# Mixing layers: values collected four dimensions at a time on array quarters, lora products in pairs, and the recurrence as a stage of its own

**Profile.** One profiled execution on the slowest core, in us unless ns is written; L12 is line 12 of the kernel. 1 busy time (PEld: TensorE's weight loads), 2 busy tenths in 40 slices (PEclk: granted clock), 3 DMA queues, 4 the chain that ended last, 5 costly groups with the idle time before them and its releaser, 6 DMA issues.

```text
span 1660.6 us, 36309 instructions
## 1 busy us (share of the span) xinstructions
PE 1554.8 (94%) x15629; PEld 1326.2 (80%) x15629; DVE 996.0 (60%) x1702; ACT 747.6 (45%) x1354; POOL 384.4 (23%) x453
## 2 busy tenths in 40 slices
PE   7798999999888788999999999989999999999898
PEld 5576777677666577899999999878999999998797
DVE  5677888888878534554444444575554444455754
ACT  3447667566564544333333333453333333334521
POOL 3542533634613122012202220220220122050000
PEclk9999999999999999999999999999999999999999
DMA  6000000000000101000000000000000020000000
GB/s 202 7 7 14 1 15 7 7 15 1 8 8 2 48 5 61 2 33 33 27 8 33 33 5 31 33 21 14 33 34 2 33 84 33 2 2 2 1 27 26
DMA packets 25984, 39.78 MB, mean 24 GB/s; under 512 B 11648, under 2 KB 20704, under 8 KB 23264
## 3 DMA queue, kind: packets, MB, share of 16 engines
q1 hardware_dynamic: 25824, 37.46, 6.8%
HBM read 35.36 MB, written 2.10 MB: 23 GB/s over the span
## 4 chain that ended last, share of the span: by engine, by line
PE 57%; DVE 4%; ACT 1%; DVEq 1%; issue 0%
PE ps L1353 34%; PE ps L1394 11%; PE ps L1379 4%; PE ps L1462 4%; PE ps L1501 2%; PE ps L1368 2%; DVE h_lo L1656 1%; PE ps L1474 1%; DVE xn L1647 1%; PE ps L1361 1%; DVEq L1655 0%; DVE st L1634 0%; DVE v L1692 0%; DVE xres L1675 0%; DVE e L1706 0%
## 5 line engine op out<-in xcount | busy, mean ns | idle before, releaser
L1675 DVE TENSOR_TENSOR xres<-ps,xres 128x1024 f32<-128x1024 f32 x64 | 78.4, 1224 | 261.2 <-PE ps L1394 261.2
L1558 ACT ACTIVATE c_hi<-ps,hb 128x512 fp32r<-128x512 f32 x128 | 81.1, 685 | 268.1 <-PE ps L1379 268.1
L1325 POOL CAST w_hi<-early 128x512 fp32r<-128x512 f32 x60 | 34.5, 617 | 706.9 <-PE ps L1394 701.1
L1353 PE MATMUL ps<-w_hi,ctx_hi 128*128 128x256 f32 x512 | 149.1, 291 | 1.3 <-ACT k3T L1576 1.3
L1394 PE MATMUL ps<-w_hi,c_hi 128*128 128x256 f32 x512 | 144.4, 282 | 6.3 <-DVE c_lo L1666 6.3
L1692 DVE TENSOR_TENSOR v<-ps,vb 128x512 f32<-128x512 f32 x128 | 87.8, 690 | 94.2 <-PE ps L1353 94.2
L1353 PE MATMUL ps<-w_lo,ctx_hi 128*128 128x256 f32 x512 | 144.0, 281 | 0.0
L1394 PE MATMUL ps<-w_hi,c_lo 128*128 128x256 f32 x512 | 143.9, 281 | 0.0
L1394 PE MATMUL ps<-w_lo,c_hi 128*128 128x256 f32 x512 | 143.8, 281 | 0.0
L1353 PE MATMUL ps<-w_hi,ctx_lo 128*128 128x256 f32 x512 | 143.8, 281 | 0.0
L1164 POOL TENSOR_TENSOR work<-rT,work 128x512 f32<-128x512 f32 x64 | 84.2, 1316 | 191.0 <-DVE work L995 190.0
(11 more groups left out here) (262 smaller groups left out, 4001.3 us busy)
## 6 DMA issues: line engine op xcount, KB each, us to landing
early<-in_w SPq DMA_DIRECT2D x16, 1024.0 KB, 4.9
early<-in_vrows SPq DMA_DIRECT2D x16, 256.0 KB, 5.2
cin<-in_ctx SPq DMA_DIRECT2D x8, 256.0 KB, 3.1
wsq<-in_sq SPq DMA_DIRECT2D x1, 2048.0 KB, 8.2
cinb<-in_ctx SPq DMA_DIRECT2D x8, 256.0 KB, 2.7
xn<-in_fc SPq DMA_DIRECT2D x2, 1024.0 KB, 9.5
out<-xres SPq DMA_DIRECT2D x4, 512.0 KB, 2.9
xres<-in_x SPq DMA_DIRECT2D x1, 1792.0 KB, 9.6
```

Source lines behind the costliest of these rows:

```text
L1353: last = pe.matmul(out, a, b, start=n == 0, stop=n == len(every) - 1)
L1558: act.activation(c_hi[:, hd].rearrange("p (a x) -> p a x", a=2), ps[:, BC:BC + 2, hd * GT // 2:(hd + 1) * GT // 2], ACT.Identity, bias=hb[ ...
L1675: ve.tensor_tensor(xres[:, tiles(g), :], ps[:, BO:BO + 2, :].rearrange("p a (b x) -> p (a b) x", x=E), xres[:, tiles(g), :], ALU.add).then ...
```

**Starting point.**

| what | value |
|---|---|
| time, median of 3 runs | 1663.66 us (1659.85 to 1664.09) |
| the profiled execution's own time | 1662.33 us |
| span of the profile | 1660.6 us |
| PE busy, share of the span | 1554.8 us (94%) |
| DVE busy | 996.0 us (60%) |
| ACT busy | 747.6 us (45%) |
| POOL busy | 384.4 us (23%) |
| mean granted TensorE clock | 0.986 |

**Reference program.**

```python
# per sequence: heads H=32 of size S=8, E = H*S = 256
xn = ln(x); sx = shift(xn) - xn
xxx = tanh((xn + sx*maa_x) @ maa_w1)            # five loras of 32
mix_i = xn + sx*(stack_i + xxx_i @ maa_w2[i])   # i = k, w, v, r, g
k, v, r, g = mix_k@Wk.T, mix_v@Wv.T, mix_r@Wr.T, silu(mix_g@Wg.T)
w = exp(-exp(time_decay + tanh(mix_w@decay_w1)@decay_w2))
for t in range(64):                             # state: [H, S, S]
    y[t]  = r[t] @ (faaaa * outer(k[t], v[t]) + state)
    state = outer(k[t], v[t]) + w[t] * state
x = x + (group_norm(y) * g) @ Wo.T
xn = ln(x); ...                                 # feed-forward, gated
x = x + sigmoid(xr@ffn_Wr.T) * (relu(xk@ffn_Wk.T)**2 @ ffn_Wv.T)
```

**Change tried.** The collect of the recurrence takes four value dimensions in one step: each goes with a 128x32 selector to its own 32 columns of the array, and so to 32 partitions of PSUM, in place of a 128x128 selector that puts every dimension in its place. The order of channels that this leaves is met by reordering Wv's columns, the spreading rows and the centring matrix once at the start. The products with the second lora matrix are issued as (0, 1), (2, 3), (4), with the two of a pair on different rows of the array. Part `r` now ends with the collects; group norm, output projection and feed-forward are a new part `s`, with semaphores of its own, that works in bank R1 alone. Four buffers hold what GpSimd made, where there were two. The strings in `TAKE` are new.

```diff
+        LORAS = [(0, 1), (2, 3), (4,)]
...
-                for i in range(MIX):
-                    yield f"lora out {i}"
...
+                for two in LORAS:
+                    yield f"lora out {two[0]}"
...
+                        for i in two:
+                            at, part = (32 * i, 0) if i < 4 else (0, 1)
+                            last = mm(chan((A1, A0)[i % 2])[:, c, :], w2m[at:at + LORA, part, c * P:(c + 1) * P], th[at:at + LORA, part, :])
...
-                def collect(d):
+                def collect(n):
...
-                    pe.wait_ge(GR.sem, GR.at(g, f"read {d}"))
+                    pe.wait_ge(GR.sem, GR.at(g, f"read {n * Q + Q - 1}"))
                     for c in HALVES:
-                        last = mm(chan(R1)[:, c, :], sel[:, d, :], pr[:, d % 2, c, :], d == 0 and c == 0, d == S - 1,
-                                  skip_group_check=True)
+                        for q in range(Q):
+                            last = mm(ps[32 * q:32 * q + 32, R1, c * MT:(c + 1) * MT], heads[:, 0, n, :], pr[:, q, c, :],
+                                      n == 0 and c == 0, n == 1, skip_group_check=True)
...
                 yield "spread 0"
...
                 if later(g):
-                    pe.wait_ge(AR.sem, AR.at(g - 1, "ffn tanh"))
+                    pe.wait_ge(VR.sem, VR.at(g - 1, "bonus v"))
...
                 for d in D[1:]:
+                    if d == Q + 2:
+                        yield "collect 0"
+                        if later(g):
+                            pe.wait_ge(VS.sem, VS.at(g - 1, "x2"))
+                        collect(0)
                     yield f"spread {d}"
                     pe.wait_ge(VR.sem, VR.at(g, f"kv {d - 1}"))
                     spread_values(d)
-                    yield f"collect {d - 1}"
-                    if d == 1 and later(g):
-                        pe.wait_ge(VR.sem, VR.at(g - 1, "x2"))
-                    collect(d - 1)
...
+            def part_s(g):
                 yield "cen"
...
-                    last = mm(chan(R0)[:, c, :], centre, att[:, c, :])
+                    last = mm(chan(R1)[:, c, :], centre, att[:, c, :])
...
-                turn_tiles(R0, xn2).then_inc(PR.sem, PR.one("x1"))
+                turn_tiles(R1, xn2).then_inc(PS.sem, PS.one("x1"))
...
-                to_tokens(R0, W["fWr"], xr).then_inc(PR.sem, PR.one("ffn r"))
+                pe.wait_ge(VS.sem, VS.at(g, "xr"))
+                pe.wait_ge(AS.sem, AS.at(g, "kk"))
+                to_tokens(R1, W["fWr"], xr).then_inc(PS.sem, PS.one("ffn r"))
                 yield "ffn v"
-                pe.wait_ge(AR.sem, AR.at(g, "kk"))
-                to_tokens(R1, W["fWv"], kk).then_inc(PR.sem, PR.one("ffn v"))
+                pe.wait_ge(AS.sem, AS.at(g, "ffn tanh"))
+                to_tokens(R1, W["fWv"], kk).then_inc(PS.sem, PS.one("ffn v"))
...
-                    if d >= 2:
-                        gp.wait_ge(PR.sem, PR.at(g, f"collect {d - 2}"))
-                    gp.tensor_tensor(pr[:, d % 2], rT[:], sc[:, d % 2], ALU.mult).then_inc(GR.sem, GR.one(f"read {d}"))
+                    if d >= Q:
+                        gp.wait_ge(PR.sem, PR.at(g, "collect 0"))
+                    gp.tensor_tensor(pr[:, d % Q], rT[:], sc[:, d % 2], ALU.mult).then_inc(GR.sem, GR.one(f"read {d}"))
```

More of the change, by code:

```diff
@@ L57 @@
     "tensor": [
[L58 to L62, removed]
+        "aaaaaaaaaaarrrarrarrarraarrasasaaasaarsrsraasbrsrsrarbbrbrbbabararaasaasabasrabsbbrbabsrbsrascrscrbb",
@@ L69 @@
+        "ssbscsbbbssscbcbscsbbbbbbbcbcbccbbbccbccccbc",
     ],
     "vector": [
[L71 to L74, removed]
+        "aaaaaaaabrrrrrrrarrrararrrarrraarbsaaassrrrssrrsrasrrarrasrrrrrrarbbaabaarsabbsbsrrraasrsbrscarrsbrb",
@@ L79 @@
-        "rccbcccc",
+        "aaaaaarrarrrrrrrrrrrrrraaaarbraaarrrrrrrrrrrrarraaaarraarrrbrrrrrrrrrraraaraaracacrrrrrrrrrrrrrarbca",
+        "arraaaacrrrrrrrrrrbrrrraaaaaacacrrrrrrrbrrrrrarraarrcaacaarrrrrrrrbrrrrraararrccraaraarrrbrrrrrrrrrc",
+        "rrcbcccc",
     ],
@@ L149, in mixers @@
         sb = alloc(stack)
+        Q = 4
         wsq = sb("wsq", [P, len(SQ), C, E])
@@ L189, in mixers @@
         kv = sb("kv", [P, 2, C, MB, L])
[L190 to L193, removed]
+        work = sb("work", [P, 2 + Q, C, MT])
+        sc, pr = work[:, 0:2], work[:, 2:2 + Q]
+        tail = sb("tail", [P, 2, C, MT])
+        cen, sq = tail[:, 0], tail[:, 1]
+        xk, kk, xr, receptance = tail[:, 0], tail[:, 0], tail[:, 1], tail[:, 1]
         zr = sb("zr", [P, C, MT])
@@ L272, in mixers, with by_dim @@
             sem(n) for n in ("constants_ready", "spread_ready", "heads_made", "widen_made", "widen_read"))
-        folded, fold_read = sem("values_folded"), sem("fold_read")
+        folded, fold_read, values_arranged = sem("values_folded"), sem("fold_read"), sem("values_arranged")
         w3_in = sem("layer3_weights_loaded")
-        SQ_A = 8
+        SQ_A, WV = 8, SQ.index("Wv")
         HALVES = range(C)
         D = range(S)
-        PA = Steps(sem("tensor_a_steps"), ["ctx", "x", "lora in"] + [f"lora out {i}" for i in range(MIX)]
+        def by_dim(ap):
+            return ap.rearrange("p (h a q) -> p q a h", a=S // Q, q=Q)
+        LORAS = [(0, 1), (2, 3), (4,)]
+        PA = Steps(sem("tensor_a_steps"), ["ctx", "x", "lora in"] + [f"lora out {two[0]}" for two in LORAS]
                    + ["decay in", "k", "v", "r", "decay out", "g"])
@@ L283, in mixers @@
         GA = Steps(sem("gpsimd_a_steps"), ["ctx"] + [f"mix {i}" for i in range(MIX)] + ["v lo"])
-        PR = Steps(sem("tensor_r_steps"), ["spread 0"] + [x for d in D[1:] for x in (f"spread {d}", f"collect {d - 1}")]
-                   + ["bonus", f"collect {S - 1}", "cen", "var", "wide", "out", "x1", "ffn k", "ffn r", "ffn v"])
-        AR = Steps(sem("scalar_r_steps"), ["row", "sq", "cen", "gn sd", "blocks", "sd 1", "xn 1", "xs 1", "kk", "ffn tanh"])
+        PR = Steps(sem("tensor_r_steps"), [f"spread {d}" for d in D[:Q + 2]] + ["collect 0"] + [f"spread {d}" for d in D[Q + 2:]]
+                   + ["bonus", "collect 1"])
+        PS = Steps(sem("tensor_s_steps"), ["cen", "var", "wide", "out", "x1", "ffn k", "ffn r", "ffn v"])
+        AS = Steps(sem("scalar_s_steps"), ["row", "sq", "cen", "gn sd", "blocks", "sd 1", "xn 1", "xs 1", "kk", "ffn tanh"])
         VR = Steps(sem("vector_r_steps"), ["ruk"] + [x for d in D for x in (f"kv {d}", f"scan {d}")]
-                   + ["bonus v", "att", "gn rs", "y", "mv 1", "rs 1", "xr", "x2"])
+                   + ["bonus v"])
+        VS = Steps(sem("vector_s_steps"), ["att", "gn rs", "y", "mv 1", "rs 1", "xk", "xr", "x2"])
         GR = Steps(sem("gpsimd_r_steps"), ["first 0"] + [x for d in D for x in ([f"first {d + 1}"] if d + 1 < S else []) + [f"read {d}"]])
@@ L338, in _ @@
                       (dw1[:], k["dec_w1"]), (dw2[:], k["dec_w2"]))
-            constants(wa_in, (wsq[:, 0:SQ_A], k["sq"][:, 0:SQ_A]), (probs[:, 0:2].rearrange("p r (s n) -> p (r s) n", n=P), k["sel"][:, 0]),
-                      (sel[:], k["sel"][:, 1]), (blk[:], k["blocks"]))
+            spread_in = probs[:, 0:2].rearrange("p r x -> p (r x)")
+            by_head = k["sel"][:, 0].rearrange("(h d) s n -> d h (s n)", d=S)
+            constants(wa_in, (wsq[:, 0:WV], k["sq"][:, 0:WV]), (att[:], k["sq"][:, WV]), (wsq[:, WV + 1:SQ_A], k["sq"][:, WV + 1:SQ_A]),
+                      (blk[:], k["blocks"]),
+                      *((spread_in[bass.ds(d % Q * 32 + d // Q * P // S, P // S), :], by_head[d]) for d in D))
             constants(s0_in, *((s0[:, c], k["s0_dram"][:, c]) for c in HALVES))
@@ L434, in part_a @@
                 last.then_inc(PA.sem, PA.one("lora in"))
-                for i in range(MIX):
-                    yield f"lora out {i}"
-                    if first and i in (0, 2):
+                for two in LORAS:
+                    yield f"lora out {two[0]}"
+                    if first and two[0] < 4:
                         idle(C0, 4)
-                    if i == 0:
+                    if two[0] == 0:
                         pe.wait_ge(AA.sem, AA.at(g, "th"))
-                    if i >= 2:
-                        pe.wait_ge(VA.sem, VA.at(g, f"mixp {i - 2}"))
-                    at, part = (32 * i, 0) if i < 4 else (0, 1)
+                    else:
+                        pe.wait_ge(VA.sem, VA.at(g, f"mixp {two[-1] - 2}"))
                     for c in HALVES:
-                        last = mm(chan((A1, A0)[i % 2])[:, c, :], w2m[at:at + LORA, part, c * P:(c + 1) * P], th[at:at + LORA, part, :])
-                    last.then_inc(PA.sem, PA.one(f"lora out {i}"))
+                        for i in two:
+                            at, part = (32 * i, 0) if i < 4 else (0, 1)
+                            last = mm(chan((A1, A0)[i % 2])[:, c, :], w2m[at:at + LORA, part, c * P:(c + 1) * P], th[at:at + LORA, part, :])
+                    last.then_inc(PA.sem, PA.one(f"lora out {two[0]}"))
                 yield "decay in"
@@ L461, in part_a @@
```

(117 more changed lines are left out.)

90 lines of the change are left out of this document (47 added, 43 removed).

**Predicted.** The prediction took TensorE to bind in the mixing layers; collects (51 us) and lora outputs (17 us) take 68 us off it, three quarters of which, 50 us, gives 1614 us, with 1588 to 1640 us in 8 of 10 cases.

**Effect.** Run time went down by 2.5%.

With the change the kernel takes 1620.03 us (median, 1617.78 to 1628.36), against 1663.88 us before in the same comparison: a ratio of 0.9754, 95% interval 0.9735 to 0.9773, 44 us less.

The account below looks back on a forecast made before the run.

Parts of the forecast that it names:

- TensorE binds: In the mixing layers, the first 600 us, TensorE, busy 526.82 us, sets the pace, with VectorE at 438.94 us not far behind.
- The collects: In the recurrence, a turn saves six of eight collects at about 1.06 us each: 6.4 us, 51 us in eight turns.
- four quarters run at once: In the new collects, matmuls on four array quarters overlap, so sixteen records should cost about 1.06 us.
- The lora pairs: Lora outputs paired on two row groups: two of five go, 2.1 us a turn, 17 us in eight.
- The discount: In the mixing layers, TensorE and VectorE wait for each other in fixed order, so three quarters of 68 us count: 50 us.
- The split of the recurrence from norm and feed-forward: The recurrence no longer waits for the feed-forward of the turn before, letting more work overlap; no size given.
- The way to the other side: The chain through the shared PSUM bank becomes the longest loop, adding 4 us to each turn: 1695 us; slower had 0.07.

**Why the prediction was right in its time and wrong in its account.**

**The main cause.** The gain of 44 us needs two things at once: the order of the steps in which a turn's recurrence runs beside the norm and feed-forward of the turn before, and the TensorE time that the quarters save. With quarters and pairs put into the old kernel and its old order the time was 1658.8 us, 3 us better than before. With the new code and order, lora pairs included, but the collects on the whole array it was 1652.2 us, about 10 us better than before. With both it is 1620.0 us. The new code in the old order took 1689.0 us, slower than before. So the order carries the result: by it the same code is 25 us slower or 44 us faster than before, and only in the new order do the collects pay, 32 us of the 38 us that they save. In the mixing layers the two orders of the new code differ by 74 us: TensorE waits 41 us longer in the old one, and its matmuls take 33 us longer at a granted clock of 0.92 instead of 0.97.

**"TensorE binds" was the step that failed.** The forecast read it from TensorE's busy time, 527 of 600 us. With quarters and pairs in the old order 47 us of TensorE work went, and the profiled execution's mixing layers ended at 606.6 us instead of 606.3 us (by the median of ten executions 3 us were gained): TensorE's waits rose by 23 us, and the rest went into matmuls at a lower granted clock (mean 0.92, before 0.97). In two of the turns of that kernel, at nearly full clock, TensorE was busy 10.9 us less, and the turns fell only from 67.2 to 65.1 us and from 62.8 to 59.7 us. So the clock took part of it, and the fixed order, in which each engine's steps wait in line for those of other parts, another; a run that holds the clock up while TensorE waits was not made, and their shares stay open. Leaving out the norm's scaling gave nothing there either (1666.1 us): the step behind the norm stood in VectorE's line anyway and came only 1.2 us earlier.

**The collects were over-sized.** The forecast took 1.06 us for each of 64 collects, from one place in the timeline, and a saving of 51 us. Over all of them the step to the next start was 0.85 us (54.6 us), because 40 of the 64 are followed by a spread that starts 0.75 us behind; the place taken was one where the shape of the tiles on the array changed before and behind the collect. The saving was 38 us. That four quarters run at once was right: 16 records took 1.07 us, and 3.62 us when put back on the whole array.

**The lora pairs were over-sized.** The forecast was 17 us; the timeline gives 8.7 us. In the kernel before, 18 of the 40 outputs already stood next to each other, and in seven of these nine cases the eight records took 1.07 us without being made into a pair. These had nothing to gain.

**The discount was for the wrong reason.** Three quarters of 68 us, 50 us, came near 44 us, because the terms, rightly sized, add up to 47 us, and nearly all of it was kept: TensorE's idle time in the mixing layers was 73.8 us before and 74.1 us after. Two engines waiting for each other took nothing extra. Two errors met, and it was luck that the size came out near.

**The split of the recurrence from norm and feed-forward had no term of its own.** The forecast named it as something that "lets more work overlap" and gave it no time. It turned out to be the condition for the rest. That the order could not be had without the split was argued from the code (the old part issues the spread behind the feed-forward in one sequence), not run. Nor was another order tried for the old code with quarters and pairs, which might have kept more than 3 us.

**The way to the other side was real.** The forecast's rival was that the shared bank makes the turn's chain longer by 4 us and gives 1695 us. With the new code in the old order norm and feed-forward took 3.6 us more a turn than in the old kernel with quarters and pairs, and the kernel 1689.0 us. In the new order they are longer still, 37 us, but 24 us of the turn overlap, and there leaving out the norm's scaling gave nothing (1619.2 us), though the step behind it came only 1.2 us earlier and the loop through the bank as a whole isn't ruled out.

**What sets the pace now** stays open. With the collects cut to one column the kernel took 1628.7 us, no less than 1620.0 us; but at a lower clock (0.95 against 0.97 over the mixing layers) TensorE was still busy 484.7 us, against 486.5 us, so the run doesn't clear TensorE. VectorE is busy 90% of the middle stretch and is a candidate; no run shows it.

**What to carry to other kernels.**

A high busy share in a pipeline of fixed order doesn't tell that the engine binds: take the work away in the old order and see whether the end moves, because an engine can be both full and not the pace. Read the granted clock beside it: part of what is taken away can come back as slower matmuls. When a stage stands in a closed ring with itself (here the next turn's first step came 0.4 us behind the start of the last), count what breaking the ring allows before counting what the cheaper instructions save. And size a term by its mean step over all occurrences in the timeline, not by one of them; neighbours may already overlap.

**What the runs showed of the hardware.**

Four 128x32 products of 256 columns ran side by side: 16 records in 1.07 us, against 3.62 us for the same 16 on the whole array, 3.4 times faster. The Trainium skill, "TensorEngine Tiling (Array Packing)", section "Overview", gives up to 4 times where a dimension is at most 32; the trace comes near that.

A change of tiling cost about 0.2 us. In the timeline before, the four records of a collect took 0.86 us to the next start between products that, like them, use the whole array, and 1.06 us between products on 32 rows:

```profile
304.84 0.66 PE L369 MATMUL ps<-eye,cn 128*128 128x128 f32 x4
305.33 1.03 PE L363 MATMUL ps<-work,sel 128*128 128x256 f32 x4
306.19 0.60 PE L369 MATMUL ps<-eye,x 128*128 128x128 f32 x4
...
317.97 1.14 PE L363 MATMUL ps<-th,w2m 32*128 32x256 f32 x8
319.04 1.13 PE L363 MATMUL ps<-work,sel 128*128 128x256 f32 x4
320.10 1.10 PE L363 MATMUL ps<-ke,q1T 32*64 32x128 f32 x32
```

The Trainium skill, "TensorEngine Tiling (Array Packing)", section "Tiling Modes", says that changing the tiling mode drains the array; the trace agrees that a change costs time.

Products on different row groups overlapped without being issued as a pair: two lora outputs in separate steps took 1.07 us when they were neighbours and the second had nothing to wait for (the eight records at 317.97 us), and one alone 1.05 to 1.06 us.

In the old order, work taken from TensorE came back in part as a lower clock. With quarters and pairs there the granted clock averaged 0.94 over the middle of the mixing layers, before 0.99; in the new order, with the same work taken, it was 1.00. In the timeline of that kernel in the old order the granted clock was 1.00 from 155 to 162 us, 0.50 from 168.4 to 171.6 us, after waits of 1.61 and 1.45 us, and 1.00 again from 175 to 180 us, after matmuls without a wait. At 0.50 the same eight records took 2.08 us, near twice the 1.14 us: these are the two levels of 1.2 and 2.4 GHz. The Trainium skill, "TensorE: Matmul & The Clock Gate", section "Part 1: The HAM clock gate", says that the throttled state is the default and that activity releases it; the trace agrees: the clock fell behind waits and rose behind work.
